# Routed experts of layer 2: matrices fetched per image, layers in groups of 8 images, norm folded into the closing product

### Which function is being tuned?

```python
route = jnp.repeat(route_id, n_tok // route_id.shape[0])
h = jax.nn.relu(flat @ Wi.T + bi)
for l in range(n_layers):
    shared = (jnp.einsum('nd,shd->snh', h, Ws[l]) + bs[l][:, None, :]).mean(axis=0)
    routed = jnp.zeros_like(h)
    for e in range(n_experts):
        ye = h @ Wr[l, e].T + br[l, e]
        routed = routed + jnp.where((route == e)[:, None], ye, 0.0)
    h = jax.nn.relu(shared + routed + h)
out = h @ Wo.T + bo
...
h = _layernorm(h + _L2_ffn_ref(h, ...), axis=-1)
```

### Which lines change?

The early load of all expert matrices and GpSimd's work on them are gone. SyncE reads the routes and fetches the two matrices of each image, with their biases, from a table laid out by expert: 32 images during `recurrent1` and 32 during `single_expert1`, into a buffer of 64 images. In `routed2` the shared matrix plus identity is multiplied with 408 columns (8 images) at a time into PSUM, and each image's own product is accumulated onto it. ScalarE does bias and relu of the first layer, VectorE of the second. The closing product is two accumulated matmuls per tile, whose weights have the mean over the features taken out and bring residual and output bias in; `flat_norm` has no mean to remove and works in three parts. Some buffers share memory now.

```diff
     def later_weights():
 
         padded["layers 1-3"] = sb("padded1", [P, 4224])
-        W["x_stacked"] = sb("x_stacked", [P, TP // 2])
+        W["x_stacked"] = edge_src[:, 0:TP // 2].bitcast(F32)
         padded_end[0] = 0
         for n in ("B_re", "B_im"):
             weight64("attn1", n, P, A["L1_attn_" + n])
@@ -153,14 +153,9 @@
             loads["attn2"] += [(W["a2"][0:D, i], A["L2_attn_W" + n]), (W["a2b"][:, i], spread(A["L2_attn_b" + n], D))]
         weight64("ffn2", "f2wi", P, A["L2_ffn_Wi"])
         weight("ffn2", "f2bi", [P, 1], column(A["L2_ffn_bi"]))
-        W["f2w"] = sb("w_f2w", [P, 2, 16, P + 1])
         weight("ffn2", "f2ws", [P, 2, P], A["L2_ffn_Ws"].rearrange("l i o -> i l o"))
         weight("ffn2", "f2bs", [P, 2], A["L2_ffn_bs"])
-        weight("ffn2", "f2br", [P, 2, 16], A["L2_ffn_br"])
         weight("ffn2", "f2wo", [P, D], A["L2_ffn_Wo"])
-        weight("ffn2", "f2bo", [P, D], spread(A["L2_ffn_bo"], P))
-        for layer in range(2):
-            loads["ffn2"].append((W["f2w"][:, layer, :, 0:P], A["L2_ffn_Wr"][layer].rearrange("e i o -> i e o")))
         route.append(sb("route", [1, IMAGES], I32))
         loads["ffn2"].append((route[0], row(A["L2_ffn_route_id"])))
         weight("attn3", "a3q", [D, 8, D], A["L3_attn_wq"].rearrange("h e d -> e h d"))
...
         ctx.close()
+
+    def flat_norm(name, ctx, first_bank, z_ready):
+
+        mark = lambda n: sem(name + n, ctx)
...
+        feat_of = lambda c: feat[0:D, CHUNKS[c][0]:CHUNKS[c][0] + CHUNKS[c][1]]
+
+        def begin(dve):
+            nc.vector.memset(eps[:], LN_EPS).then_inc(eps_set, 1)
+
+        def on_vector(dve):
+            def reduce(k):
+                dve.wait_ge(squared, k + 1)
+                nc.vector.tensor_reduce(var[k][:], squares[:, parts[k]], AX.X, ALU.add).then_inc(var_done, 1)
+
+            def scale(k):
+                dve.wait_ge(std_done, k + 1)
+                nc.vector.reciprocal(rstd[k][:], var[k][:]).then_inc(inverted, 1)
+                dve.wait_ge(inverted, k + 1)
+                n = parts[k].stop - parts[k].start
+                wide = rstd[k][:].rearrange("p (t a) -> p t a", a=1).broadcast_to([P, n, D])
+                nc.vector.tensor_tensor(tok[:, parts[k]], z[:, parts[k]], wide, ALU.mult).then_inc(tok_done, 1)
+
+            reduce(0)
+            reduce(1)
+            scale(0)
+            reduce(2)
+            scale(1)
+            scale(2)
+            for c in range(1, len(CHUNKS), 2):
+                dve.wait_ge(turned, c + 1)
+                nc.vector.tensor_copy(feat_of(c), turned_of(c)).then_inc(copied, 1)
+
+        def on_scalar(act):
+            def square(k):
+                act.wait_ge(z_ready, k + 1)
+                nc.scalar.activation(squares[:, parts[k]], z[:, parts[k]], ACT.Square).then_inc(squared, 1)
+
+            def root(k):
+                act.wait_ge(var_done, k + 1)
+                nc.scalar.activation(var[k][:], var[k][:], ACT.Sqrt, bias=eps[:, 0:1], scale=1.0 / D).then_inc(std_done, 1)
+
+            act.wait_ge(eps_set, 1)
+            nc.scalar.activation(spare[:], eps[:], ACT.Sqrt)
+            square(0)
+            square(1)
+            root(0)
+            square(2)
+            root(1)
+            root(2)
+            for c in range(0, len(CHUNKS), 2):
+                act.wait_ge(turned, c + 1)
+                nc.scalar.copy(feat_of(c), turned_of(c)).then_inc(copied, 1)
+
+        def on_tensor(pe):
+            for c, (start, n) in enumerate(CHUNKS):
+                if c % 2 == 0:
+                    pe.wait_ge(tok_done, min(c // 2 + 1, 3))
+                for j in range(n // P):
+                    mm = nc.tensor.transpose(turned_of(c)[:, j * P:(j + 1) * P], tok[:, start // P + j, :], ident[:])
+                mm.then_inc(turned, 1)
+
+        return begin, on_vector, on_scalar, on_tensor, z
+
+    READY_AT = (7, 15, 25)
 
...
@@ -1383,7 +1453,18 @@
         experts("e0_", "ffn0", 4, 1, W["f0w1"], W["f0b1"], W["f0w2"], W["f0b2"])
 
 
+    routes_in = sem("routes_in")
+    held = ExitStack()
+
+    def fetch_routed(sp, first, last):
+
+        wait_weights(sp, "ffn2")
+        for b in range(first, last):
+            e = sp.value_load(route[0][0:1, b:b + 1], min_val=0, max_val=15)
+            sp.dma_start(W["mine"][:, b], A["L2_ffn_routed"][ds(e, 1)].rearrange("a i l o -> (a i) l o")).then_inc(routes_in, 16)
+
     def recurrent1():
+        W["mine"] = sb("w_mine", [P, IMAGES, 2, P + 1], ctx=held)
         ctx = ExitStack()
         local = lambda name, shape, dt=F32: sb(name, shape, dt, ctx)
         mark = lambda name: sem(name, ctx)
@@ -1408,6 +1489,10 @@
         z = psum[:, 4 * BANK:4 * BANK + TILES * D]
         block = ctx.enter_context(nc.Block())
 
+        @block.sync
+        def _(sp):
+            fetch_routed(sp, 0, IMAGES // 2)
+
         @block.gpsimd
         def _(pool):
             nc.gpsimd.iota(step_no[:], [[1, S]], base=0, channel_multiplier=0,
@@ -1532,6 +1617,10 @@
             "h_done", "gelu_done", "g_done", "exp_wanted", "exp_given", "y_done", "y_read", "z_part", "dve_done",
             "gates_ready", "biases_added"))
         block = inner.enter_context(nc.Block())
+
+        @block.sync
+        def _(sp):
+            fetch_routed(sp, IMAGES // 2, IMAGES)
 
         @block.tensor
         def _(pe):
...
         k_high, k_sum = local("k_high", [R, H, HD]), local("k_sum", [R, H, HD])
         weights = local("weights", [S, H, S])
         v_turn = local("v_turn", [S, H, HD * R])
-        mixed = local("mixed2", [S, D, R])
-        mixT = local("mixT2", [D, TP])
+        mixed = qkv_all[0:S].rearrange("p i x -> p (i x)")[:, 0:D * R].rearrange("p (d r) -> p d r", r=R)
+        mixT = feat[0:D]
...
@@ -1668,17 +1755,6 @@
             pool.wait_ge(pad_set, 1)
             nc.gpsimd.memset(mixT[:, T:TP], 0.0).then_inc(pad_set, 1)
             pool.wait_ge(pad_set, 2)
-
-
-            chain, ww = Chain(pool, merged), W["f2w"]
-            wait_weights(pool, "ffn2")
-            for l in range(2):
-                shared_w = W["f2ws"][:, l].rearrange("p (a o) -> p a o", a=1).broadcast_to([P, 16, P])
-                eye = ident[:].rearrange("p (a o) -> p a o", a=1).broadcast_to([P, 16, P])
-                chain.step(nc.gpsimd.tensor_tensor(ww[:, l, :, 0:P], ww[:, l, :, 0:P], shared_w, ALU.add))
-                chain.step(nc.gpsimd.tensor_tensor(ww[:, l, :, 0:P], ww[:, l, :, 0:P], eye, ALU.add))
-                chain.step(nc.gpsimd.tensor_tensor(ww[:, l, :, P], W["f2br"][:, l], W["f2bs"][:, l:l + 1].broadcast_to([P, 16]),
-                                                   ALU.add))
 
         @block.tensor
         def _(pe):
@@ -1802,43 +1878,31 @@
         ctx = ExitStack()
         local = lambda name, shape, dt=F32: sb(name, shape, dt, ctx)
         mark = lambda name: sem(name, ctx)
-        TURN = 8
-        h0, h2 = local("h0", [P, TP]), local("h2", [P, TP])
-        h1 = [local("h1_%d" % q, [P, S]) for q in range(TURN)]
-        mine = [[local("mine%d%d" % (q, l), [P, P + 1]) for l in range(2)] for q in range(TURN)]
-        (in_done, in_read, staged, one_done, one_read, two_done, two_read, pad_set, z_done,
-         passed, dve_passed) = (mark(n) for n in (
-             "in_done", "in_read", "staged", "one_done", "one_read", "two_done", "two_read", "pad_set",
-             "z_done", "passed", "dve_passed"))
-        z = psum[:, 0:TILES * D]
-        ww = W["f2w"]
-        place = lambda first, q: bank(first + q % 4)[:, 0:S]
-
-        ORDER = [(1, q) for q in range(4)] + [(layer, q + 4 * (layer == 1)) for q in range(4) for layer in (2, 1)] + [
-            (2, q) for q in range(4, TURN)]
+        h0, h1, h2 = local("h0", [P, TP]), local("h1", [P, T]), local("h2", [P, TP])
+        base = local("base", [P, 2, P])
+        biases = local("biases", [P, 2, IMAGES])
+        out_w, keep = local("out_w", [P, D]), local("keep2", [P, D])
+        sums = local("sums2", [P, 2])
+        (in_done, in_read, base_set, biases_set, one_done, one_read, two_done, two_read, pad_set, keep_set, tail_set,
+         dve_done, z_done) = (mark(n) for n in (
+             "in_done", "in_read", "base_set", "biases_set", "one_done", "one_read", "two_done", "two_read", "pad_set",
+             "keep_set", "tail_set", "dve_done", "z_done"))
+        begin_norm, norm_vector, norm_scalar, norm_tensor, z = flat_norm("n2f_", ctx, 0, z_done)
+        mine = W["mine"]
         block = ctx.enter_context(nc.Block())
+
+        def cols_of(b):
+
+            return slice(b * S, (b + 1) * S)
 
         @block.gpsimd
         def _(pool):
             nc.gpsimd.memset(h2[:, T:TP], 0.0).then_inc(pad_set, 1)
 
-            wait_weights(pool, "ffn2")
-            nc.gpsimd.tensor_tensor(tok[:], tok[:], W["f2bo"][:].rearrange("p (a f) -> p a f", a=1).broadcast_to([P, TILES, D]),
-                                    ALU.add).then_inc(pad_set, 1)
-
-        @block.vector
-        def _(dve):
-            wait_weights(dve, "ffn2")
```

(135 more changed lines are left out.)

### What does the profiler show before the change?

How to read it: one execution, slowest core, us unless ns; L and a number is a source line. 1 busy time by engine, 2 the same in 40 slices (tenths; PEclk the granted TensorE clock), 3 DMA queues, 4 the chain that set the end, 5 groups by cost and what they waited for, 6 DMA issues and landing times. The chain is left out here.

```text
span 1224.5 us, 18990 instructions
## 1 busy us (share of the span) xinstructions
PE 915.3 (75%) x7093; PEld 656.0 (54%) x7093; DVE 804.0 (66%) x1589; ACT 364.9 (30%) x603; POOL 224.3 (18%) x200
## 2 busy tenths in 40 slices
PE   0996489846988982945659947395986799977996
PEld 0996448845777771233446416363776455542332
DVE  7999934336888876749962997725233588734556
ACT  3443032111101113420023010314552556654551
POOL 2000050007777740000000917001000000000000
PEclk9998695567999996986658988567555789977998
DMA  9850006000001110000000000000000000000001
GB/s 212 155 98 14 1 10 153 18 9 9 8 8 8 8 5 0 1 1 0 1 1 1 0 0 1 1 1 1 1 0 0 1 2 2 2 0 1 2 1 28
DMA packets 39661, 23.30 MB, mean 19 GB/s; under 512 B 21670, under 2 KB 38054, under 8 KB 39334
## 3 DMA queue, kind: packets, MB, share of 16 engines
q1 hardware_dynamic: 35494, 21.00, 8.4%
q0 software_dynamic: 4096, 1.32, 1.7%
HBM read 21.20 MB, written 1.10 MB: 18 GB/s over the span
## 5 line engine op out<-in xcount | busy, mean ns | idle before, releaser
L917 POOL DMA_INDIRECT got<-node_table,idx x128 | 128.9, 1007 | 37.4 <-issue 34.0
L963 PE MATMUL psum<-placed,is_lo 128*128 128x260 f32 x512 | 120.8, 396 | 16.5 <-DVE placed L1045 16.5
L963 PEld LDWEIGHTS psum<-placed,is_lo 128*128 128x128 f32 x512 | 99.2, 196 | 35.3 <-DVE placed L1045 20.0
L326 PE MATMUL psum<-hi_masks,lo_masks 128*128 128x128 fp8e4 x1024 | 59.6, 222 | 27.9 <-DVE hi_masks L410 27.4
L1045 DVE TENSOR_TENSOR placed<-is_hi,psum 128x2080 f32<-128x2080 f32 x32 | 72.8, 2318 | 2.5 <-DVE psum L1038 2.2
L326 PEld LDWEIGHTS psum<-hi_masks,lo_masks 128*128 128x128 fp8e4 x1024 | 58.7, 99 | 29.3 <-DVE hi_masks L410 27.8
L1310 ACT ACTIVATE e_hidden<-psum,w_f3b 128x832 f32<-128x832 f32 x64 | 57.8, 950 | 47.8 <-PE psum L1253 47.8
L1253 PE MATMUL psum<-x_stacked,padded 64*128 64x416 f32 x256 | 58.9, 582 | 4.1 <-ACT e_hidden L1310 2.2
L314 PE MATMUL psum<-by_col,w_tok 64*64 64x204 f32 x800 | 37.3, 342 | 31.3 <-ACT by_col L365 30.8
L1840 DVE COPY mine<-w_f2w 128x129 f32 x128 | 25.2, 241 | 53.6 <-ACT h L1885 36.2
L548 PE MATMUL psum<-ident,tok 128*64 128x128 f32 x130 | 23.6, 366 | 47.6 <-DVE tok L521 47.6
(11 more groups left out here) (485 smaller groups left out, 2013.5 us busy)
## 6 DMA issues: line engine op xcount, KB each, us to landing
rows<-in_x SPq DMA_DIRECT2D x48, 224.0 KB, 6.6
got<-node_table,idx POOLq DMA_INDIRECT x128, 2.5
padded<-in_L_ffn_W SPq DMA_DIRECT2D x17, 64.0 KB, 2.3
e_dst<-in_L_ffn_edge_index SPq DMA_DIRECT2D x1, 1024.0 KB, 4.9
e_src<-in_L_ffn_edge_index SPq DMA_DIRECT2D x1, 1024.0 KB, 7.5
w_tok<-in_L_tok_weight SPq DMA_DIRECT2D x2, 400.0 KB, 8.8
w_f1wd<-in_L_ffn_Wd SPq DMA_DIRECT2D x2, 256.0 KB, 4.0
w_f3w<-in_L_ffn_W SPq DMA_DIRECT2D x8, 64.0 KB, 2.2
```

Of the source, the lines that this page charges most:

```text
L326: mm = nc.tensor.matmul(bank(4)[:, 0:P], lo[:, P * j:P * (j + 1)], hi[:, :, 8 * j:8 * j + 8], start=(c == 0 and j == 0), stop=(c == COUNTI ...
L917: nc.gpsimd.indirect_dma_start(got[q][:, j, :], None, table, bass.IndirectOffsetOnAxis(ap=idx[q][:, j:j + 1], axis=0)).then_inc(gathered[q ...
L963: mm = nc.tensor.matmul(bank(4 + k)[:, 0:260], is_lo[q][:, j, :], placed[q % 2][:, j, k * HALF:(k + 1) * HALF, :].rearrange("p t f -> p (t ...
```

### How fast was the old version?

| what | before |
|---|---|
| median of 3 runs | 1223.01 us (1220.78 to 1224.36) |
| the profiled execution's own time | 1226.31 us |
| its span | 1224.5 us |
| TensorE busy, share of the span | 915.3 us, 75% |
| VectorE busy | 804.0 us, 66% |
| ScalarE busy | 364.9 us, 30% |
| GpSimd busy | 224.3 us, 18% |
| moved by DMA | 23.30 MB, mean 19 GB/s |
| 580 to 700 us: DMA share, rate | 0.00, 1 GB/s |
| 745 to 805 us: GpSimd busy | 17.37 us |

### What happened to the run time?

Run time went down by 2.4%.

| what | before | after |
|---|---|---|
| median | 1223.68 us (4 runs, 1220.78 to 1225.22) | 1193.1 us (4 runs, 1190.95 to 1196.27) |
| the profiled execution's own time | 1226.31 us | 1190.95 us |
| its span | 1224.5 us | 1189.2 us |
| mean granted clock | 0.804 | 0.832 |

The ratio of the times is 0.9759, 95% interval 0.9735 to 0.9784. The spans of the two profiled executions lie 35.3 us apart, the medians 30.6 us: the first execution took longer than each of the four runs beside it, the second was the fastest of its four.

A forecast was written before the change was run, and what follows sets the result against it. The prediction took TensorE and the copies feeding it to bound the changed stretch, 99.9 us. At full clock, loop 48, closing product 15 and norm 6 made 69 us, 31 less: 1193 us forecast, range 1181 to 1234.

The forecast's parts named there:

- the clock decides: Loop, closing product and norm: 69 us at full clock, 31 less, against 111 us in all at half clock.
- the loop would hold it: Loop over the images in `routed2`: it starts at full clock and stays high through most of the stage.
- the long wait goes: Loop over the images: its only long wait disappears, one of the reasons given for the full clock to hold.
- a dense run of narrow matmuls: Evidence from the profile before that narrow matmuls keep the clock: 34 in 3.00 us at 1.00.
- added work only: Loop: 32 added shared-matrix instructions of 408 columns, 0.37 us each at full clock; called pure extra work in the half-clock case.
- The closing product at the full clock, 15 us: After the loop: doubled to 104 instructions at 0.143 us each, 15 us.
- the other side: Rival: clock falls and stays at half, stage 111 us, end at 1234 us; chance of slower 0.25.
- A narrow matmul at 0.143 us: Loop: each of 256 small matmuls kept costs 2.00/14 = 0.143 us at full clock.
- The wide instruction at 0.37 us: Loop: each of 32 shared-matrix instructions of 408 columns costs 0.37 us, scaled from 0.46 us for 512 columns.
- The norm at 6 us behind the closing product: After the closing product: 6 us in place of 15.3, without mean removal and with parts running under the product.
- The sum: Loop 48 us, closing product 15, norm 6: 69 us, 31 less than the 99.9 us before.
- The transfers at nothing: Matrix fetches fall into the two stages before, which have hardly any DMA traffic; put at nothing.

### Why was the prediction right in its total, and where a step failed?

The total was right: 1193 us was forecast and 1193.1 us measured. The way to it was not right in every step: two errors of over 6 us each cancelled, so that the total came out so closely is luck.

The main cause: TensorE held the full clock, 2.4 GHz, through the whole loop over the images. Before, the granted clock was 1.00 until 856 us and 0.50 from 858 us on, and the loop took 73.3 us; after, it was 1.00 for all of 39.7 us, and the loop took 41.4 us with the wait at its end. This is 31.9 of the 35.3 us between the two profiles. Leaving out the copies is not what paid by itself: at the half clock the new work would take about 77 us, more than before. This is an estimate: with a wait put back in each group the clock was 0.50, and a layer of a group of 8 images took 4.81 us, of which there are 16.

- That the clock decides, and that the loop would hold it: right. The reason given was half of it. The prediction said that the clock would stay because the long wait goes, and that a dense run of narrow matmuls had kept it elsewhere; it counted the shared product as added work only. This step failed. With the shared products (408 columns wide) left out and no waits, 256 narrow matmul instructions of 51 columns in one unbroken row lost the clock within 6 us, and that loop took 52.4 us, longer than with the extra work in it. With the shared products kept and a wait of 1.75 us put back in each group, the clock fell within 1 us behind the first wait, the loop took 91.4 us and the kernel 1240.68 us. In this loop both were needed: no such waits, and wide products between the narrow ones. The dense run that the prediction took as its witness loads 51 columns of weights for 51 columns of data; the narrow matmuls here load 128 for 51. A nearer witness stood in the same trace: in `single_expert1` 40 instructions with 128 columns of weights and 8 of data, in one row, lost the clock 2.6 us after their start.
- The closing product at the full clock, 15 us: wrong, 21.3 us. It too is back-to-back work of narrow matmuls, 128 columns of weights for 64 of data, and the clock went from 1.00 to 0.50 between 892 and 893 us and stayed there for 19.7 us. A wait of 1.70 us stands right in front of it; no run separates what the wait and the narrow matmuls did there. The product of before, cited for the other side, had shown the half clock too: 0.218 us per instruction throughout.
- A narrow matmul at 0.143 us: mis-sized. It was taken from a stretch of the old loop in which TensorE was busy 2.00 of 2.00 us by the modelled ends, but its weight loads only 1.75: it was not a dense run. Without waits it took 0.108 us, so that the loop took 41.4 us in place of 48, with a wait of 1.70 us at its end that the sum left out. The wide instruction at 0.37 us was right, 0.75 us for two, although the row behind it counted two instructions of 256 columns among the 14 as 512 wide.
- The norm at 6 us behind the closing product: 7.1 us, nearly right. But with 21.3 us in front of it, folding did not pay: closing and norm took 28.5 us, and with the old norm alone put back 26.0 us.
- The sum: 48 + 15 + 6 = 69 us forecast, 41.4, 21.3 and 7.1 us measured, together 69.9 before rounding. The loop was 6.6 us better, and the closing product 6.3 us worse. Taken from the 1223.01 us before, the 31 us that the sum saves give 1192 and not 1193 us.
- The transfers at nothing: right. 64 fetches of 129 KB ran at up to 90 GB/s in the mean of a slice of 29.7 us, and the two stages that they ran in took 190.1 us, against 190.2 us before.

The Trainium skill, on the page "TensorE: Matmul & The Clock Gate", section "What's actually happening", says that the engine's default state is the throttled one and that activity releases it. The kernel with the waits put back agrees, since 0.50 returned after the first wait of 1.81 us. Two rows do not fit it, and here the measurement decides: the closing product kept the records busy 19.70 of 19.70 us and stayed at 0.50, and the narrow matmuls alone went to 0.50 in an unbroken row.

### What carries over to other kernels?

Look at the granted clock of a stretch before pricing its matmuls, and price a change at both levels: here the same loop is worth 41 or 77 us. A stream of narrow float32 matmuls that reloads 128 columns of weights each time can look fully busy and still lose the clock; a wide product in between, even as added work, can be what holds it, as long as TensorE need not wait for the other engines: 1.75 us of waiting in each group, with the wide products in place, went with 0.50. A fold that saves VectorE work by doubling a product of that narrow kind has to be weighed at the half clock.

### What did the runs show of the hardware that was not expected?

- TensorE, busy in an unbroken row by the records, went from 1.00 to 0.50: narrow matmuls alone, before 856 us, after a start at 850.27 us. In `single_expert1` of the kernel before, 40 narrow instructions in a row did so 2.6 us after their start at 659.13 us.
- With more work the loop was shorter: 288 instructions in 39.7 us with the shared products, against 256 in 50.7 us without them.
- Once down, the clock did not come back in 79 us of work with wide products and waits of 1.75 us (855 to 934 us, with the waits put back). In `recurrent1` of the kernel before it did come back, behind four instructions of 408 columns in a row: 0.50 from 583 to 586 us, 1.00 from 587.80 to 590 us.
- A narrow matmul with its weight load cost 0.204 us at the half clock in an unbroken row and 0.108 us at the full clock, a factor of 1.9. The load itself slowed too, from 186 ns for the shortest to 333 ns at the median, in the kernel with the narrow matmuls alone. The Trainium skill, on the page "TensorE: Matmul & The Clock Gate", section "Back-to-back issue gap", says that the spacing of such pairs is set by both the load and the matmul. That the weight loads were busy 10.00 of 10.00 us in that kernel fits the part of the load; no run here tells the two parts from each other.
